# Later turns, low parts by TensorE in the first layer, and reordered steps in the second layer of a fused two-layer block

## What was changed

In the first layer a transposed item is turned three slots behind its rounding where it was two, and weight tiles have seven buffers where there were five. The low part of two items of each unit is made by TensorE, which adds minus the high part to the transposed bank, and copied out by ScalarE. The product of silu(gate) and up is made by VectorE from PSUM, one slot later; ScalarE's copy of up and GpSimd's product go. In the second layer VectorE adds two up groups where it added one, and GpSimd adds one part where it added two. From the fourth step on VectorE does its five additions from PSUM first, then the product, the decode and the low part in SBUF; GpSimd's addition waits for the low part of the step before. The gate sums have three buffers. TensorE does the eight products of a full step in a row, and then the down products.

```diff
-    product_at = {S0 + PER * u + 2: u for u in range(U1)}
+    product_at = {S0 + PER * u + 3: u for u in range(U1)}
     down_at = {S0 + PER * (u + 2) + 2: u for u in range(U1 - 2)}
-    GATE_FIRST, UP_FIRST, DOWN_FIRST = 3, 3, 2
+    GATE_FIRST, UP_FIRST, DOWN_FIRST = 3, 2, 1
...
-    TURN_LAG = 2
     PE_LOW = 10
+    low_by_pe = set(range(PE_LOW)) | {item_at[s] for s in range(S0 + PER, T0 - PER) if (s - S0) % PER in (1, 3)}
+
+
+    turned_in = {}
+    for s, n in item_at.items():
+        if s < T0 - 1:
+            turned_in.setdefault(min(s + (3 if s >= S0 - 1 else 2), T0 - 1), []).append(n)
+    last_w = index[("w", NW - 1)]
+    turned_in[T0 - 1].remove(last_w)
...
-        NL, NA, NSC = 5, 3, 4
+        NL, NA, NSC = 7, 3, 5
...
-        Z, H = XE, V
-        up_copy, y_scaled = U, U_parts
+        Z, H, NH = XE, L, 3
+        y_scaled = U_parts
...
-                values = pU[u % 2][:]
                 dve.wait_ge(silu_ready, u + 1)
                 dve.wait_ge(up_ready, u + 1)
-                dve.tensor_tensor(values, V[:, u % 2], values, ALU.mult).then_inc(h_ready, 1)
+                dve.tensor_tensor(V[:, u % 2], V[:, u % 2], pU[u % 2][:], ALU.mult).then_inc(h_ready, 1)
...
+            def up_group(i, g):
+
+                if g == 1:
+                    dve.wait_ge(up_first_ready, i + 1)
+                else:
+                    dve.wait_ge(up_summed, i * UP_ADDED + g - 1)
+                dve.wait_ge(group_ready, i * 2 * DB + DB + g + 1)
                 u = U[:, i % 2, 0:width(i)]
-                dve.scalar_tensor_tensor(out=u, in0=group_bank(i, DB + 1)[:, 0:width(i)], scalar=group_s[:, steps[i][0], DB + 1:DB + 2],
+                dve.scalar_tensor_tensor(out=u, in0=group_bank(i, DB + g)[:, 0:width(i)], scalar=group_s[:, steps[i][0], DB + g:DB + g + 1],
                                          in1=u, op0=ALU.mult, op1=ALU.add).then_inc(up_summed, 1)
 
+            def up_groups(i):
+                for g in range(1, UP_ADDED + 1):
+                    up_group(i, g)
...
+                if s in product_at:
+                    hidden(product_at[s])
                 if following is not None:
                     maxima(following)
-                if item_at.get(s - TURN_LAG, 0) >= PE_LOW:
-                    low(item_at[s - TURN_LAG])
+                for n in turned_in.get(s, ()):
+                    if n not in low_by_pe:
+                        low(n)
...
+                if HB <= i < NSTEP:
+                    up_groups(i)
...
-                    codes(decoded_at(i))
-                if i < NSTEP:
-                    up_second(i)
+                    decode(decoded_at(i))
+                if i < HB:
+                    up_groups(i)
                 if i:
                     h3_low(i - 1)
                 for body in beside.get(i, ()):
                     body()
-                if decoded_at(i) is not None:
-                    fp4_value(decoded_at(i))
...
-            def hidden(u):
-
-                pool.wait_ge(silu_ready, u + 1)
-                pool.wait_ge(up_copied, u + 1)
-                pool.tensor_tensor(V[:, u % 2], V[:, u % 2], up_copy[:, u % 2], ALU.mult).then_inc(h_ready, 1)
...
-                pool.wait_ge(up_summed, i + 1)
-                for k in (0, 1):
-                    wait(pool, part_added, 2 * i + k)
-                    pool.wait_ge(part_ready, 2 * i + k + 1)
-                    pool.tensor_tensor(u, u, U_parts[:, k, 0:width(i)], ALU.add).then_inc(part_added, 1)
+                pool.wait_ge(up_summed, UP_ADDED * (i + 1))
+                if HB <= i < NSTEP - 1:
+                    pool.wait_ge(h3lo_ready, i)
+                for k in range(UP_PARTS):
+                    wait(pool, part_added, UP_PARTS * i + k)
+                    pool.wait_ge(part_ready, UP_PARTS * i + k + 1)
+                    pool.tensor_tensor(u, u, part_of(i, k)[:, 0:width(i)], ALU.add).then_inc(part_added, 1)
...
-            for i in range(HB, NSTEP + 1):
-                if decoded_at(i - 1) is not None:
-                    fp4_low(decoded_at(i - 1))
-                if i < NSTEP:
-                    add_parts(i)
+            for i in range(HB + 1, NSTEP + 1):
+                add_parts(i - 1)
+                if decoded_at(i - 2) is not None:
+                    fp4_low(decoded_at(i - 2))
...
-                if s - TURN_LAG in item_at:
-                    high(item_at[s - TURN_LAG])
+                for n in turned_in.get(s, ()):
+                    high(n)
...
-                if item_at.get(s - TURN_LAG, PE_LOW) < PE_LOW:
-                    low(item_at[s - TURN_LAG])
+                for n in turned_in.get(s, ()):
+                    if n in low_by_pe:
+                        low(n)
...
-                    fp4_high(decoded_at(i - 1))
+                    fp4_codes(decoded_at(i - 1))
                 for body in amid.get(i, ()):
                     body()
-                if i < NSTEP:
+                if i < HB:
                     up_first(i)
-                    up_part(i, 2)
-                if i == NSTEP - 1:
+                    if i:
+                        h3_high(i - 1)
+                    silu3(i)
                     up_part(i, 3)
-                if i:
+                elif i < NSTEP:
+                    up_first(i)
+                    silu3(i)
+                    up_part(i, 3)
+                if i and decoded_at(i - 1) is not None:
+                    fp4_value_high(decoded_at(i - 1))
+                if i >= HB:
                     h3_high(i - 1)
-                if i < NSTEP:
-                    silu3(i)
-                if i < NSTEP - 1:
-                    up_part(i, 3)
                 for body in beside.get(i, ()):
...
+                split = [n for n in turned_in.get(s, ()) if n >= PE_LOW and n in low_by_pe]
                 if s in gate_at:
-                    gate(gate_at[s], range(GATE_FIRST))
+                    gate(gate_at[s], range(2))
+                    for n in split:
+                        remainder(n)
+                    gate(gate_at[s], range(2, GATE_FIRST))
                 if s - 1 in gate_at:
                     gate(gate_at[s - 1], range(GATE_FIRST, DB))
                 if s in up_at:
                     up(up_at[s], range(UP_FIRST))
                 if s - 1 in up_at:
                     up(up_at[s - 1], range(UP_FIRST, DB))
+                    for n in split:
+                        remainder(n)
                 if s in down_at:
                     down(down_at[s], range(DOWN_FIRST))
                 if s - 1 in down_at:
...
                     products(i, (0, 1, 2, 3))
                 if i == HB - 1:
                     turn3(2)
-                if i >= 2 and i != HB:
                     down3(i - 2, 0)
                 if i == 0:
                     turn_item(hidden_of[3])
                 if i < NSTEP:
                     products(i, (4, 5, 6))
-                if i == NSTEP - 1:
+                if i == HB - 1:
+                    down3(i - 2, 1)
+                if i < NSTEP:
                     products(i, (7,))
-                if i >= 2 and i != HB:
+                if i > HB:
+                    down3(i - 2, 0)
                     down3(i - 2, 1)
-                if i < NSTEP - 1:
-                    products(i, (7,))
                 if i == 0:
                     down(LATE[3])
                 if i == HB - 1:
```

More of the change, by code:

```diff
@@ L171, in build @@
         scale = sbuf("mx_scales", [P, NSC, NS])
-        largest = sbuf("late_maxima", [P, 2, NS])
-        rinv = sbuf("h_scale_inverses", [P, 2, NS])
         XE = sbuf("x_quantised", [P, NT, D])
@@ L255, in build @@
             sem(f"q_{n}") for n in ("maxima", "scale", "inverse", "values", "abs", "rounder", "rounded", "sub", "dequantised", "turned", "hi", "remainder", "lo"))
-        gate_ready, up_ready, silu_ready, up_copied, h_ready, down_done, y_scaled_ready, y_added = (
-            sem(n) for n in ("gate_ready", "up_ready", "silu_ready", "up_copied", "h_ready", "down_done", "y_scaled_ready", "y_added"))
+        gate_ready, up_ready, silu_ready, h_ready, down_done, y_scaled_ready, y_added = (
+            sem(n) for n in ("gate_ready", "up_ready", "silu_ready", "h_ready", "down_done", "y_scaled_ready", "y_added"))
         shift_loaded, group_s_loaded, group_s_ready = sem("shift_loaded"), sem("group_s_loaded"), sem("group_s_ready")
@@ L309, in maxima_of @@
         def maxima_of(n):
-            kind, i = items[n]
-            return largest[:, i % 2] if kind == "h" and i >= U1 else values_bank(n)[:, D - 2 * NS:D - NS]
+            return values_bank(n)[:, D - 2 * NS:D - NS]
         def fp4_hi(b):
@@ L335, in build, with part_of @@
         NSTEP = len(steps)
+        def part_of(i, k):
+            return U_parts[:, (UP_PARTS * i + k) % 2]
         def turned3_bank(q):
@@ L341, in build @@
         final_sum = [group_end[u] for u in LATE]
-        last_w = index[("w", NW - 1)]
         def columns(i):
@@ L356, in build @@
```

(77 more changed lines are left out.)

## The program it belongs to

```python
x = x + tanh(g_xattn[0]) * xattn0(layernorm(x), ctx, ctx)
x = x + tanh(g_ffn[0]) * ffn0(layernorm(x), gate_w, up_w, down_w)
x = x + tanh(g_xattn[1]) * xattn1(layernorm(x), ctx, ...)
x = x + tanh(g_ffn[1]) * ffn1(x_normed, gate_up_packed, gate_up_scales, down_packed, down_scales)

def mx_dequant(t):                     # blocks of 32 along the last dimension
    scales = maximum(max_abs(blocks) / 448, 1e-30)
    return fp8_e4m3(blocks / scales) * scales

def ffn0(x, ...):                      # D = 512, inner 2048
    h = silu(mx(x) @ mx(gate_w).T) * (mx(x) @ mx(up_w).T)
    return mx(h) @ mx(down_w).T

def ffn1(x, ...):                      # fp4 weights, inner 1408, a scale per group of 128
    h = silu(x @ gate.T) * (x @ up.T)
    y = h @ down.T
    return y / sqrt(mean(y * y) + 1e-6)
```

## Where the time went without the edit

| | before |
|---|---|
| time, median of 3 | 399.19 us (398.88 to 399.54) |
| the profiled execution | 399.07 us, span 397.3 us on core 2 |
| busy share of the span | PE 80%, DVE 82%, POOL 66%, ACT 59% |
| 160 to 190 us (first layer) | PE 25.07, DVE 26.64, ACT 19.42, POOL 27.23 us busy of 30 |
| 340 to 360 us (second layer, full steps) | PE 18.14, DVE 19.34, ACT 14.73, POOL 12.76 us busy of 20 |
| 360 to 380 us | PE 19.19 us busy of 20 in 81 matmuls |
| DVE on 128x512, mean of one | L557 681 ns, L542 685 ns, L563 663 ns, L569 687 ns |
| ACT on 128x512, mean of one | L1056 631 ns, L1051 591 ns, L1069 596 ns |

### One profiled run, no edit

One profiled execution on the slowest core, in us unless ns is written; L12 is line 12 of the kernel. 1 busy time (PEld: TensorE's weight loads), 2 busy tenths in 40 slices (PEclk: granted clock), 3 DMA queues, 4 the chain that ended last, 5 costly groups with the idle time before them and its releaser, 6 DMA issues. The chain is left out here.

```text
span 397.3 us, 5051 instructions; the slowest of 8 cores (392.9 to 397.3 us)
## 1 busy us (share of the span) xinstructions
PE 317.4 (80%) x1408; PEld 240.4 (61%) x1408; DVE 323.9 (82%) x642; ACT 232.8 (59%) x414; POOL 263.2 (66%) x271
## 2 busy tenths in 40 slices
PE   0889858986888988889888898983685788899983
PEld 0777636834656666667655676862474566667762
DVE  2789989578888899888988878757688689999954
ACT  3589686366467666676656763320433567777742
POOL 4587756467698977889788895408456446657552
PEclk9989986599899999999999999996676999999998
DMA  7728311010214712122221000200000011211002
GB/s 204 245 58 261 73 34 55 10 44 28 79 53 82 220 60 79 55 53 55 79 79 54 29 0 3 65 2 0 0 2 16 17 34 35 66 34 35 2 0 106
DMA packets 15188, 23.89 MB, mean 60 GB/s; under 512 B 2101, under 2 KB 5941, under 8 KB 15160
## 3 DMA queue, kind: packets, MB, share of 16 engines
q1 hardware_dynamic: 15160, 23.57, 20.6%
HBM read 22.51 MB, written 1.05 MB: 59 GB/s over the span
## 5 line engine op out<-in xcount | busy, mean ns | idle before, releaser
L864 POOL TENSOR_TENSOR w_tiles<-w_tiles,rounders 128x512 f32<-128x512 f32 x48 | 56.0, 1167 | 29.2 <-ACT rounders L1056 29.1
L892 POOL TENSOR_TENSOR up_sums<-up_sums,up_parts 128x512 f32<-128x512 f32 (+1 forms) x28 | 36.1, 1290 | 31.2 <-DVE up_sums L673 27.2
L65 PE MATMUL bank<-mx_weights_hi,xT_hi 128*128 128x512 f32 x128 | 55.5, 434 | 0.0
L1290 PE MATMUL bank<-identity,w_tiles 128*128 128x128 f32 x192 | 32.8, 296 | 27.3 <-POOL w_tiles L866 26.9
L866 POOL TENSOR_TENSOR w_tiles<-w_tiles,mx_scales 128x512 f32<-128x512 f32 x48 | 50.9, 1061 | 3.8
L1056 ACT ACTIVATE rounders<-w_tiles 128x512 bf16<-128x512 f32 x48 | 30.3, 631 | 36.6 <-DVE w_tiles L563 36.6
L65 PE MATMUL bank<-mx_weights_hi,xT_lo 128*128 128x512 f32 x128 | 51.6, 403 | 0.0
L65 PE MATMUL bank<-mx_weights_lo,xT_hi 128*128 128x512 f32 x128 | 51.5, 402 | 0.0
L1290 PEld LDWEIGHTS bank<-identity,w_tiles 128*128 128x128 f32 x192 | 22.1, 147 | 44.8 <-POOL w_tiles L866 43.4
L65 PE MATMUL bank<-mx_weights_hi,hT_hi 128*128 128x512 f32 x96 | 40.4, 421 | 8.9 <-DVE hT_lo L569 7.6
L1051 ACT ACTIVATE rounders<-bank 128x512 bf16<-128x512 f32 x68 | 40.2, 591 | 0.5 <-DVE bank L557 0.5
(11 more groups left out here) (160 smaller groups left out, 831.4 us busy)
## 6 DMA issues: line engine op xcount, KB each, us to landing
w_tiles<-in_w_tiles SPq DMA_DIRECT2D x48, 256.0 KB, 2.6
fp_words<-in_fp_packed SPq DMA_DIRECT2D x11, 192.0 KB, 2.3
fp_scales_bc<-in_fp_down_scales SPq DMA_DIRECT2D x11, 128.0 KB, 3.0
x_residual<-in_x SPq DMA_DIRECT2D x2, 512.0 KB, 5.9
ctx_tiles<-in_ctx SPq DMA_DIRECT2D x2, 512.0 KB, 7.6
ctx_transposed<-in_ctxT SPq DMA_DIRECT2D x2, 512.0 KB, 9.3
W_inT_sb<-in_W_inT SPq DMA_DIRECT2D x1, 1024.0 KB
W_outT_sb<-in_W_outT SPq DMA_DIRECT2D x1, 1024.0 KB
```

The costliest lines, as they stand in the source:

```text
L65: mm = pe.matmul(out, stationary[a], moving[b], start=first and n == 0, stop=last and n == 2)
L864: pool.tensor_tensor(v, v, A[:, n % NA], ALU.subtract).then_inc(unrounded, 1)
L892: pool.tensor_tensor(u, u, U_parts[:, k, 0:width(i)], ALU.add).then_inc(part_added, 1)
L1290: mm = pe.matmul(target[:, k * P:(k + 1) * P], src[:, k * P:(k + 1) * P], ident[:], is_transpose=True, start=k == 0 or not more, stop=k == ...
```

## Measured

Change in run time: -3.3%.

The changed kernel takes 386.19 us (median of 4 runs, 385.36 to 387.19) against 399.03 us of the kernel before beside it: ratio 0.9673, 95% interval 0.9645 to 0.9700, so about 13 us or 3.3% faster.

A forecast was written before the change was run, and what follows sets the result against it. VectorE was taken to pace the first layer, a TensorE loop the second layer's full steps. 399.2 - 8.8 (0.73 us in 12 units) - 1.5 (half steps, tail) = 388.9, stated as 390.0 us because slots seldom pack fully; range 385.0 to 395.5.

The forecast's parts named there:

- VectorE sets the pace, its slots are nearly gapless, and only 0.51 us of a unit is waiting.: First layer: a 12.58 us unit is four nearly gapless VectorE slots (12.1 us) plus 0.51 us waiting for GpSimd's product.
- The forecast by work alone, 11.4 us: First-layer unit counting VectorE's work only: 12.58 - 0.51 + 0.68 - 1.37 = 11.4 us; 11.85 us was taken instead.
- TensorE's wait for GpSimd is off this path.: First layer: TensorE's 35.9 us of waiting for GpSimd was said not to lie on VectorE's pace-setting path.
- The half-sentence that the third slot is what lets the shorter VectorE slot be used: First layer: the third slot of lag lets the shorter VectorE slot be used; no size of its own given.
- The round trip between ScalarE and VectorE needs about 2.7 us.: First-layer slots without the subtraction: 0.63 + 0.60 + 0.59 + 0.67 us with handovers, putting a unit at up to 12.1 us.
- The product on VectorE at 0.68 us, the low part at 0.69 us.: First-layer unit: VectorE gains the product, about 0.68 us, and loses two low-part subtractions of 0.69 us (1.37).
- Contention in SBUF lengthens the fp4 value from 0.7 to 1.79 us.: Second-layer full step: VectorE's value takes 1.79 us beside GpSimd's two additions (3.38 us); parted, near 0.7 us.
- A full step gains nothing, since TensorE's new order closes a loop of 7.2 us.: Second layer: full steps, 7.24 us before, gain nothing because TensorE's new order closes a loop of about 7.2 us.
- VectorE's need: Second-layer full step: VectorE needs 6.9 us after the change, the shorter value set against 0.7 us for the added up group.
- the loop: Second layer: third gate group, last product, twelve down matmuls, first product, ScalarE's scaling, three gate additions; about 7.2 us with handovers.
- The half steps with a decode and the tail give 1.5 us.: Second layer: two half steps with a decode and the tail, where one GpSimd addition goes, together save 1.5 us.
- The rival, about 401 us through the single transpose bank.: ScalarE's fullest slots delay the transpose bank's round trip; second-layer loop 0.3 us longer, about 401 us; slower given 0.06.

## Looking back

### Why the prediction was right on the whole, and where its steps missed

It was 390.0 us in a range of 385.0 to 395.5, and the kernel takes 386.19 us. Direction and range hold; the gain was put at 9 us and is 13 us. In part that is luck: by core 0 the time ahead of the second layer fell by 13.5 us where the forecast had 8.8 for the first layer, and the second layer rose by 0.5 us where it had a fall of 1.5.

**The main cause.** A unit of four slots in the first layer (a slot quantises one 128x512 item) went from 12.58 to 11.32 us, 12.6 us in ten units, and the stretch ahead of these units gave about 2 us more. Before the change no engine filled this stage: TensorE was busy for 86% of it, VectorE for 89%. What set the unit was a chain of waits in the engines' fixed orders: GpSimd's rescaled item came late for TensorE's transpose two slots later, the high part came late on ScalarE, and VectorE stood still in front of the low part, or in front of GpSimd's hidden product. The change loosens the chain by a slot, moves the product to VectorE, where its wait ends, and takes two low parts from VectorE. Only together do they pay in full: with the lag of three slots alone the unit was 12.29 us; with the lag put back to two, 12.52; with the product put back on GpSimd, 12.37; with the low parts put back on VectorE, 11.97. With all three it is 11.32. TensorE is recorded busy for 98.5% of the stage then, and the largest wait left is 9.8 us in twenty pieces ahead of transposes. That TensorE's own work is the limit now is likely and not shown: no run takes work from it, and with the lag of two the same 541 matmuls were recorded as 115.25 us busy and not 111.51. The seven weight buffers stayed in all of these runs, so what they give with the lag of three isn't known. The run with the product on GpSimd also had it one slot earlier.

**"VectorE sets the pace, its slots are nearly gapless, and only 0.51 us of a unit is waiting."** This step failed. In ten units of 125.80 us VectorE was busy for 111.96, so 1.38 us of each unit was idle. The prediction counted the wait for the product (0.36 us of a unit here) and took the rest for work; the waits for ScalarE's high part were another 1.0 us. The forecast by work alone, 11.4 us, was near the 11.32 that came, but by offsetting errors: VectorE's work in the changed kernel is 10.8 us of a unit, and 0.5 us are idle. And with the low parts on VectorE and the other two parts of the change in, a unit that was 98.6% work took 11.97 us, not the 12.75 that the same count gives (12.58 - 0.51 + 0.68).

**"TensorE's wait for GpSimd is off this path."** Failed. With the lag put back to two slots, and VectorE's work left as light as in the changed kernel (108.5 against 108.2 us in ten units), the unit was 12.52 us and nearly all of the gain was gone. The half-sentence that the third slot is what lets the shorter VectorE slot be used was right.

**"The round trip between ScalarE and VectorE needs about 2.7 us."** Mis-sized, and this is why 11.85 us was taken where 11.4 was the plain sum. The trip was summed from whole durations (0.63 + 0.60 + 0.59 + 0.67) and handovers. In the trace of the changed kernel a slot without a low part on VectorE took 2.36 us: instructions that follow one another on ScalarE start 0.54 and 0.48 us apart, though each is recorded as 0.58 to 0.63 us long.

**The product on VectorE at 0.68 us, the low part at 0.69 us.** The durations were right: 0.68 and 0.69 in the trace. The balance was not: the prediction had the move cost 0.17 us of a unit (0.68 of work for a wait of 0.51). With the product on GpSimd in the otherwise changed kernel VectorE waited 1.33 us in each unit for it, and the unit was 1.05 us longer.

**"Contention in SBUF lengthens the fp4 value from 0.7 to 1.79 us."** Right. Once GpSimd's addition ran beside VectorE's additions from PSUM, the value took 0.69 us and GpSimd's addition 1.30 us. Where GpSimd had two additions again beside VectorE's reads of PSUM they took 2.65 us, so the 3.38 us before were longer by 0.73, about the value's own length. The same pair of engines showed it again where GpSimd's work was put back to three operations: VectorE's product of two SBUF inputs started 0.18 us after a GpSimd subtraction of 1.29 us and took 1.67 us instead of 0.68, that is until the subtraction had ended and then about its own rest. The Trainium skill's page "SBUF — State Buffer", section "SBUF: two separate sides", says that VectorE and GpSimd share a pair of ports as an exclusive lock: of a VectorE instruction with two SBUF inputs and a GpSimd instruction that reads SBUF, whichever starts first has it for the whole instruction, and the other fully blocks. By that rule the product would end its own 0.68 us after the subtraction (an estimate); the trace comes near it, with 0.56 us (337.48 to 338.04).

**"A full step gains nothing, since TensorE's new order closes a loop of 7.2 us."** The outcome was right, 7.24 us before and 7.25 after. The reason is only partly shown, and VectorE's need was put too low, at 6.9 us. VectorE's 1.1 us from the value went to the second up group (0.8 us more) and to the value's wait for the decode in front of it (0.70 us from one start to the next, where an independent instruction followed after 0.48), so VectorE's chain is still 7.16 us: the step of 7.24 without the pause of 0.08 ahead of the first gate addition. In the changed kernel ScalarE's scaling ends at 343.42 us and VectorE's first gate addition starts at 343.45, so the loop and VectorE's work lie within 0.1 us of each other. Three tries to part them failed: with one up group less on VectorE the step was 7.33 us, and with half of the down products moved ahead of the last product as well 7.34, both held by the contended product; with the down products between the products it was 7.50 with one up group less and 7.88 without, held by another loop through the low part. That the loop alone would hold the step at 7.25 is not shown.

**"The half steps with a decode and the tail give 1.5 us."** Failed: the five mostly half-width steps took 29.88 us instead of 29.19 and the end 0.2 us less, so the second layer lost 0.5 us. It wasn't counted that the extra up group stands in every half step. With that group put back on GpSimd the five steps took 29.63 us, so it accounts for 0.25 of the 0.69 us, and the rest stays open. The second layer as a whole was 0.9 us shorter, most of it in the step behind these five (5.90 us instead of 6.69), and that kernel took 384.68 us.

**The rival, about 401 us through the single transpose bank.** It didn't come: in ten units ScalarE waited 2.6 us for TensorE's remainder matmuls and TensorE 3.5 us for the high parts, and the unit was 11.32 us all the same. The full steps took 7.25 us, where the rival had them 0.3 us longer.

### What to carry to other kernels

Before a stage is called bound by an engine, divide its busy time by the stretch: with three engines between 85% and 89% it was here the chain of handovers that binds, and then the lag of the pipeline and the place of each wait are worth more than work. Such parts don't add up: here the lag alone gave 0.29 us of a unit, and taking it out of the whole cost 1.20. So try them together, and judge one by taking it out of the whole, not by adding it to the old kernel. Where VectorE and GpSimd both work from SBUF, put VectorE's reads of PSUM beside GpSimd's operations, and look at what takes the time that this frees before counting it.

### What the runs showed of the hardware

In the steps of the second layer the granted clock fell to half, 1.2 GHz, on two of the eight cores (2 and 3) of the profiled run of the changed kernel, at about 310 and again at about 330 us. The other six had such a fall only where these steps begin, near 290 us. In the kernel before all eight cores had one between 294 and 306 us and none from there to the last full step. On core 3, the slowest, windows of the changed kernel (TensorE's busy time stands first behind the length, the granted clock third from the end):

```profile
325.00:330.00 5.00, 3.75 (x15) 2.15 (x14) 4.61 (x9) 2.96 (x5) 2.40 (x2) 1.00 0.27 60
330.00:332.00 2.00, 2.00 (x6) 1.51 (x7) 1.96 (x4) 1.46 (x3) 0.11 (x1) 0.52 0.04 13
```

Ahead of it TensorE had been busy for 3.75 of 5 us, with waits for VectorE's gate additions. That doesn't tell which core falls: in the same 5 us of the same program TensorE of core 1 was busy for 3.72 us, and cores 0 and 1 kept the full clock. Core 3's five full steps took 37.74 us instead of the 36.26 of core 0, and its short steps 30.86 instead of 29.88, 2.5 us in all. The time of the whole is that of the slowest core: core 3 spans 383.6 us and core 7, without such a fall, 382.8, so the fall costs this execution at most 0.8 us.
